# A three-part decoder layer: the next group's LayerNorm and gates placed inside the last value heads, the last group written out with the tail's loads, attention scores in PSUM

### Which function is being tuned?

```python
def reference(x, ctx, ...):                  # x, ctx: (16, 128, 256) f32
    x = x + gated_delta_net(layernorm(x))    # 16 key heads, 32 value heads, head size 128
    x = x + cross_attention(layernorm(x), ctx)
    return x + bitlinear_ffn(layernorm(x))   # 256 -> 1024 -> 256

def gated_delta_net(h):
    qkv = silu(causal_conv(h @ W_qkv, 4 taps)); z = h @ W_z; b = h @ W_b; a = h @ W_a
    beta = sigmoid(b); g = -exp(A_log) * softplus(a + dt_bias)
    # per head, over the 128 positions:
    #   S = S * exp(g_t); delta = beta_t * (v_t - k_t S); S += k_t delta; o_t = q_t S
    return (rmsnorm(o) * norm_gamma * sigmoid(z)) @ W_out

def cross_attention(q, kv):                  # per position: the softmax runs over 16 HEADS
    Q = q @ Wq.T + bq; K = kv @ Wk.T + bk; V = kv @ Wv.T + bv       # reshaped to (.., 16, 16)
    w = softmax(einsum('bshd,bsgd->bshg', Q, K))
    return einsum('bshg,bsgd->bshd', w, V) @ Wo.T + bo
```

### What was edited?

(1) x of the next group is loaded into a tile of its own (`xin`, over the first value heads' part of `gam`), and its LayerNorm, transposes, split and gates stand between the operations of the last two value heads and the output, on every engine; x is loaded a second time into `xg` for seeding. The gate matmuls take one unsplit f32 copy `xT` in place of the two parts. (2) The loop over groups has 3 rounds and the fourth group is written out; in it the tail's weights, inputs and residuals of the first four sequences are loaded ahead of the last store of x1. (3) The tail's scores `sc` lie in PSUM bank 3, one buffer instead of two; the attention sum moves from bank 3 to the second half of bank 2, beside the value projection.

```diff
-        xn, o = view(0, GB, D)
-        ab_e, o = view(o, GB, HV)
-        ab_y, o = view(o, GB, HV)
-        ab_a, o = view(o, GB, HV)
-        ab_l, o = view(o, GB, HV)
-        gm0, o = view(o, 8, P)
-        gm1, o = view(o, 8, P)
-        gm = [gm0, gm1]
-        assert o <= 4224
+        spare = gam[:, 0:8].rearrange("p h b t -> p (h b t)")
+        xin = spare[:, 0:GB * D].rearrange("p (b d) -> p b d", b=GB)
+        xn = spare[:, GB * D:2 * GB * D].rearrange("p (b d) -> p b d", b=GB)
+        xT = spare[:, 2 * GB * D:3 * GB * D].rearrange("p (k n) -> p k n", k=DK)
+        ab_e, ab_y, ab_a, ab_l = [spare[:, 3 * GB * D + i * GB * HV:3 * GB * D + (i + 1) * GB * HV]
+                                  .rearrange("p (b n) -> p b n", b=GB) for i in range(4)]
+        gm = [view(0, 8, P)[0], view(3200, 8, P)[0]]
...
+        TURN = (2, 4)
+        ABP = bank(5)[:, 0:GB * 2 * HV].rearrange("p (b n) -> p b n", b=GB)
...
-            with sp.Fori(0, NG) as g:
+
+            def group(g, final):
                 sp.wait_ge(group_open, g + 1)
                 apart(sp)
                 sp.wait_ge(st_x1, 16 * (g + 1))
-                sp.dma_start(xg[:, :, :], x[bass.ds(g * GB, GB)].rearrange("b p d -> p b d")).then_inc(ld_x, 16)
+                load_x(xg, g, ld_xg)
...
+                    if u == NU - 4 and not final:
+                        load_x(xin, g + 1, ld_x)
+                if final:
+                    phase_d_sync_early(nc, sp, DV, x1_dram, ctx_in, Wq, Wk, Wv, Wo, bq, bk, bv, bo, w1, w2)
...
+            with sp.Fori(0, NG - 1) as g:
+                group(g, False)
+            group(NG - 1, True)
...
+                if not final:
+                    ln_root(g + 1)
...
+            def turned(g):
                 act.wait_ge(xn_tr, g + 1)
+                apart(act)
                 for k in range(DK):
-                    nc.scalar.copy(xh[:, k, :], bank(k)).then_inc(xh_ready, 1)
...
+                if not final:
+                    turned(g + 1)
                 round_out(n0 + NU - 2, 0, NU // 2 - 1)
                 squares(n0 + NU - 1)
                 round_out(n0 + NU - 1, 1, NU // 2 - 1)
+                if not final:
+                    gate_logs(g + 1)
...
-                unit(n0 + NU - 1, KH - 1, 1, 0, 0, NU // 2 - 2, later=False, later2=False)
+                if not final:
+                    ln_stats(g + 1, range(0, 2))
+                w_open(KH - 1, n0 + NU - 1, 1)
+                onorm(n0 + NU - 3)
+                w_last(n0 + NU - 2, 0)
+                w_first(n0 + NU - 1, 1)
+                gated(n0 + NU - 3, 1, NU // 2 - 2)
+                if not final:
+                    ln_stats(g + 1, range(2, GB))
+                    ln_means(g + 1)
+                w_half(n0 + NU - 1, 1)
+                if not final:
+                    ln_apply(g + 1)
                 onorm(n0 + NU - 2)
                 w_last(n0 + NU - 1, 1)
                 gated(n0 + NU - 2, 0, NU // 2 - 1)
+                if not final:
+                    ln_low(g + 1)
                 onorm(n0 + NU - 1)
                 gated(n0 + NU - 1, 1, NU // 2 - 1)
+                if not final:
+                    gate_sum(g + 1)
                 dve.wait_ge(c_wo, n0 + NU + 2)
                 dve.wait_ge(c_low, 2 * (n0 + NU))
                 dve.wait_ge(c_ssq, n0 + NU)
                 nc.vector.tensor_copy(xg_flat, banks(0, 2)).then_inc(c_back, 1)
+                if not final:
+                    gate_decay(g + 1)
+                    gate_beta(g + 1)
                 dve.wait_ge(c_back, 3 * g + 3)
-                nc.vector.tensor_copy(xg_flat, banks(4, 2)).then_inc(group_open, 1)
...
+            def turn(g):
                 pe.wait_ge(xn_ready, GB * (g + 1))
+                apart(pe)
+                for k in range(DK):
+                    for b in range(GB):
+                        ins = nc.tensor.transpose(bank(TURN[k], GB, P)[:, b, :], xn[:, b, k * P:(k + 1) * P], ident[:, :])
+                ins.then_inc(xn_tr, 1)
...
+            def gate_rows(g):
+                pe.wait_ge(xh_ready, DK * (g + 1))
+                apart(pe)
                 for b in range(GB):
                     for k in range(DK):
-                        ins = nc.tensor.transpose(bank(k, GB, P)[:, b, :], xn[:, b, k * P:(k + 1) * P], ident[:, :])
-                ins.then_inc(xn_tr, 1)
-                pe.wait_ge(xl_ready, DK * (g + 1))
-                for b in range(GB):
-                    for k in range(DK):
-                        for part in (xh, xl):
-                            ins = nc.tensor.matmul(bank(2)[:, b * 2 * HV:(b + 1) * 2 * HV],
-                                                   part[:, k, b * P:(b + 1) * P].bitcast(F32), wab[:, k, :],
-                                                   start=(k == 0 and part is xh), stop=(k == DK - 1 and part is xl))
+                        ins = nc.tensor.matmul(ABP[:, b, :], xT[:, k, b * P:(b + 1) * P], wab[:, k, :],
+                                               start=(k == 0), stop=(k == DK - 1))
...
+                if not final:
+                    turn(g + 1)
                 step_a(last + 1, 0, this=False)
                 gtrans(last - 1)
                 outputs(last, 1)
                 wout(last - 2)
                 wout(last - 1)
+                if not final:
+                    gate_rows(g + 1)
...
-    T.sc = c.take(2, XH, XH)
+    T.sc = ps[:, 3, 0:D].rearrange("p (h g) -> p h g", h=XH)
...
+def phase_d_sync_early(nc, sp, T, x1_dram, ctx_in, Wq, Wk, Wv, Wo, bq, bk, bv, bo, w1, w2):
     P, DK = T.P, T.DK
     for i, m in enumerate((Wq, Wk, Wv, Wo)):
         sp.dma_start(T.w_raw[:, i], m.rearrange("(k p) n -> p k n", p=P)).then_inc(T.s_ld_w, 16)
     for i, m in enumerate((bq, bk, bv, bo)):
         sp.dma_start(T.bias[:, i], m.partition_broadcast(P)).then_inc(T.s_ld_w, 16)
 
+    for t in range(2):
+        sp.dma_start(T.x1[:, t], x1_dram[t]).then_inc(T.s_ld[t], 16)
+        sp.dma_start(T.cx[:, t], ctx_in[t]).then_inc(T.s_ld[t], 16)
+    sp.dma_start(T.w1_raw, w1.rearrange("(k p) n -> p k n", p=P)).then_inc(T.s_ld_f, 16)
+    sp.dma_start(T.w2_raw, w2.rearrange("(k p) n -> p k n", p=P)).then_inc(T.s_ld_f, 16)
+    for t in range(2, BUFS):
+        sp.dma_start(T.x1[:, t], x1_dram[t]).then_inc(T.s_ld[t], 16)
+        sp.dma_start(T.cx[:, t], ctx_in[t]).then_inc(T.s_ld[t], 16)
+    for t in range(BUFS):
+        sp.dma_start(T.xr[:, t], x1_dram[t]).then_inc(T.s_ldr[t], 16)
+
+
+def phase_d_sync(nc, sp, T, x1_dram, ctx_in):
...
-            v.tensor_tensor(T.sc[:, i], T.sc[:, i], T.rden[:, i].unsqueeze(2).to_broadcast([P, XH, XH]),
+            v.tensor_tensor(T.sc, T.sc, T.rden[:, i].unsqueeze(2).to_broadcast([P, XH, XH]),
                             ALU.mult).then_inc(T.s_den, 1)
             dve.wait_ge(T.s_den, 3 * t)
             dve.wait_ge(T.s_v, t)
             if whole or s >= 2:
                 dve.wait_ge(T.s_acc, t - 1)
+            if not whole and s == 1:
+                dve.wait_ge(st_x1, nstored)
...
+            if live(T, s, -1, whole):
+                dve.wait_ge(T.s_p2, t)
+            v.tensor_reduce(T.sc, T.prod1[i], X, ALU.add).then_inc(T.s_sc, 1)
             dve.wait_ge(T.s_sc, t + 1)
-            v.tensor_reduce(T.mx[:, i], T.sc[:, i], X, ALU.max).then_inc(T.s_mx, 1)
+            v.tensor_reduce(T.mx[:, i], T.sc, X, ALU.max).then_inc(T.s_mx, 1)
             dve.wait_ge(T.s_mx, t + 1)
-            v.tensor_tensor(T.sc[:, i], T.sc[:, i], T.mx[:, i].unsqueeze(2).to_broadcast([P, XH, XH]),
+            v.tensor_tensor(T.sc, T.sc, T.mx[:, i].unsqueeze(2).to_broadcast([P, XH, XH]),
                             ALU.subtract).then_inc(T.s_sub, 1)
...
+            pe.wait_ge(T.s_v, t + 2 if live(T, s, 1, whole) else T.NB)
             if whole or s >= 2:
                 pe.wait_ge(T.s_aT, t - 1)
             for k in range(DK):
                 for n in range(XH):
-                    ins = nc.tensor.matmul(ps[:, 3, k * P:(k + 1) * P],
+                    ins = nc.tensor.matmul(ps[:, 2, D + k * P:D + (k + 1) * P],
                                            T.prod2[:, n].rearrange("p h d -> p (h d)")[:, k * P:(k + 1) * P],
                                            ident[:, :], start=(n == 0), stop=(n == XH - 1))
...
-            nc.tensor.matmul(ps[:, 2, 0:D], T.pick, T.brow[:, 2 * D:3 * D], start=True, stop=False, skip_group_check=True)
...
+                if m == 2:
+                    if live(T, s, -1, whole):
+                        pe.wait_ge(T.s_aT, t)
+                    nc.tensor.matmul(ps[:, 2, 0:D], T.pick, T.brow[:, 2 * D:3 * D], start=True, stop=False,
+                                     skip_group_check=True)
```

More of the change, by code:

```diff
@@ L183, in decoder_layer @@
         ld_x = sem("ld_x")
+        ld_xg = sem("ld_xg")
         ld_wqk = [sem(f"ld_wqk{i}") for i in range(2)]
@@ L194, in decoder_layer @@
         masks = sem("masks")
-        conv_tr = sem("conv_tr")
         expA = sem("expA")
@@ L279, in decoder_layer @@
         LATE = 2
```

(109 more changed lines are left out.)

12 lines of the change are left out of this document (5 added, 7 removed).

### Where does the old version spend its time?

The page is one execution under the profiler, slowest core; times in us unless marked ns, Lnnn a source line. Parts: engine busy times, 40 slices in busy tenths (PEclk is TensorE's granted clock), DMA queues, the critical chain, the costliest instruction groups (busy, mean ns, idle before and its releaser), DMA issues.

```text
span 2640.2 us, 54501 instructions
## 1 busy us (share of the span) xinstructions
PE 2281.2 (86%) x16140; PEld 1708.4 (65%) x16157; DVE 1994.1 (76%) x2915; ACT 1396.1 (53%) x2917; POOL 1156.2 (44%) x1220
## 2 busy tenths in 40 slices
PE   6988999958988999959898999679889999478886
PEld 3864777745855777637746777448547777366774
DVE  4987787826986788638886878359878877499996
ACT  3747555515746555426475555247465555136565
POOL 0440556521621555404504565306306555388871
PEclk9989999969989999869899999789899999689997
DMA  0105121110132212101051212101241111300000
GB/s 24 44 29 184 43 63 60 58 43 23 39 111 98 64 56 64 49 25 40 22 189 44 64 57 62 49 16 40 79 137 51 61 62 52 101 21 23 26 15 15
DMA packets 168164, 151.87 MB, mean 58 GB/s; under 512 B 13584, under 2 KB 143184, under 8 KB 168080
## 3 DMA queue, kind: packets, MB, share of 16 engines
q1 hardware_dynamic: 165776, 148.69, 18.1%
q10 hardware_dynamic: 2304, 2.10, 0.2%
HBM read 112.98 MB, written 37.75 MB: 57 GB/s over the span
## 4 chain that ended last, share of the span: by engine, by line
PE 77%; DVE 8%; issue 5%; POOL 4%; ACT 3%; DMA 2%; SPq 1%; DVEq 0%; ACTq 0%; POOLq 0%
PE ps L983 13%; PE ps L1059 8%; PE ps L1071 8%; PE ps L1128 8%; PE ps L1115 6%; PE ps L1107 5%; PE ps L1085 5%; PE ps L999 5%; PE ps L975 4%; PE ps L1007 4%; PE ps L1121 3%; PE ps L1792 2%; PE ps L1080 2%; PE ps L964 1%; POOL qkm L1415 1%
## 5 line engine op out<-in xcount | busy, mean ns | idle before, releaser
L429 POOL TENSOR_TENSOR diag<-gam,kkm x224 | 163.1, 728 | 371.7 <-DVE kkm L766 323.6
L853 DVE SCALAR_TENSOR_TENSOR arena<-ps,convwb,arena 128x508 f32<-128x508 f32 (+2 forms) x384 | 284.1, 740 | 36.9 <-DVE arena L853 17.1
L482 POOL TENSOR_TENSOR gl<-arena,gh 128x512 fp32r<-128x512 f32 x128 | 163.3, 1276 | 268.9 <-ACT gh L654 268.9
L756 DVE SCALAR_TENSOR_TENSOR arena<-ps,convwb,arena 128x508 f32<-128x508 f32 (+2 forms) x384 | 255.7, 735 | 11.0 <-issue 9.2
L983 PE MATMUL ps<-xh,wh 128*128 128x512 f32 x512 | 222.1, 434 | 42.3 <-DVE arena L853 24.0
L654 ACT CAST gh<-arena 128x512 fp32r<-128x512 f32 x128 | 79.2, 619 | 328.1 <-DVE arena L889 328.1
L416 POOL TENSOR_TENSOR wl<-w_raw,wh 128x256 fp32r<-128x256 f32 x128 | 95.1, 743 | 309.5 <-ACT wh L543 309.5
L1071 PE MATMUL ps<-arena 32*32 32x224 f32 (+3 forms) x4096 | 218.8, 313 | 0.0
L983 PE MATMUL ps<-xl,wh 128*128 128x512 f32 x512 | 204.1, 399 | 0.0
L983 PE MATMUL ps<-xh,wl 128*128 128x512 f32 x512 | 202.1, 395 | 0.0
L877 DVE TENSOR_TENSOR arena<-arena,ps 32x512 f32<-32x512 f32 x128 | 88.9, 694 | 149.4 <-PE ps L1085 149.3
(11 more groups left out here) (238 smaller groups left out, 5827.5 us busy)
## 6 DMA issues: line engine op xcount, KB each, us to landing
w_raw<-in_L_attn_W_qkv SPq DMA_DIRECT2D x256, 128.0 KB, 2.4
zs_scratch<-diag SPq DMA_DIRECT2D x64, 512.0 KB, 2.9
arena<-zs_scratch SPq DMA_DIRECT2D x128, 256.0 KB, 2.8
wo<-in_L_attn_W_out SPq DMA_DIRECT2D x128, 128.0 KB, 2.1
diag<-in_L_attn_W_z SPq DMA_DIRECT2D x64, 128.0 KB, 2.6
w_raw<-in_L_attn_W_z SPq DMA_DIRECT2D x32, 128.0 KB, 2.4
zw<-in_L_attn_W_z SPq DMA_DIRECT2D x32, 128.0 KB, 2.3
arena<-in_x SPq DMA_DIRECT2D x4, 512.0 KB, 3.7
```

The source lines that it names most:

```text
L756: nc.vector.scalar_tensor_tensor(acc, bank(2 * i + part, GB, P)[:, :, 0:P - tap], convwb[:, tap, bass.ds(kh + part * KH, 1)], acc, ALU.mul ...
L853: nc.vector.scalar_tensor_tensor(acc, bank(2, GB, P)[:, :, 0:P - tap], convwb[:, tap, bass.ds(2 * kh + h + 2 * KH, 1)], acc, ALU.mult, ALU ...
```

### How fast was the old version?

| what | value |
|---|---|
| median of 3 executions | 2647.0 us (2646.78 to 2656.1) |
| the profiled execution's own time | 2641.91 us |
| its span in the profile | 2640.2 us |
| busy shares: TensorE / VectorE / ScalarE / GpSimd | 86% / 76% / 53% / 44% |
| mean granted TensorE clock | 0.926 |
| last value heads of group 1 (540 to 568 us): TensorE / VectorE busy | 17.96 / 7.44 us of 28, clock 0.65 |
| boundary between groups 1 and 2 (568 to 599 us) | 9.06 / 7.29 us of 31, clock 0.50 |
| entry into the tail (2268 to 2290 us) | 3.65 / 7.01 us of 22, DMA share 0.85 |
| two steps of the tail (2413 to 2450 us) | 30.62 / 34.92 us of 37, GpSimd 31.30 |

### What was expected?

Dependences across engines were taken to pace the value heads and VectorE to bound the tail. Boundaries 72, first group 3, entry 15 and tail steps 22 sum to 112 us saved: 2535 us, range 2508 to 2570.

### What happened to the run time?

Faster: a run takes 3.8% less time than it did.

The kernel after takes 2548.5 us (median of 4, 2546.4 to 2553.4) against 2649.2 us of before (median of 4): a ratio of 0.9618, 95% interval 0.9594 to 0.9642, about 100 us less. Its profiled execution spans 2546.4 us, 93.8 us less than that of before (whose profiled execution, 2641.9 us, lay 7 us under its median).

What follows compares the result with a forecast made beforehand.

Steps and rivals of the forecast that it cites:

- The group boundary: At three inner boundaries only the first gate product follows the last copy: 24 us saved each, 72 us.
- I count 6 us given back: Part of each boundary's 30.2 us not saved: small VectorE operations and the gate matmuls, which halve from 7.10 us.
- The first group: The first group's gate matmuls halve too, saving about 3 us.
- The entry into the tail: Before the tail's first statistics, 21.7 us of store and loads; 7 us of VectorE bias work stays: 15 us saved.
- The tail's steps: Score product and subtraction fall with scores in PSUM: 1.7 us a step, 27 over 16, 22 us after bank waits.
- The way to slower: Moved operations stretch the last heads, boundary gain lost; shared bank costs 5 us per tail step: about 2670 us; slower 0.02.

### Why was the prediction right, and where a term was mis-sized?

**Main cause of the outcome.** The kernel lost about 100 us (93.8 in the traces) for three reasons. The chain of store, load, LayerNorm and gates that stood alone between two groups was taken apart (53 us net over three boundaries). The tail's loads no longer stand alone ahead of the tail (14 us). And VectorE's score operations in the tail no longer wait for GpSimd (22 us over 15 steps and 2 behind them). Undone one at a time these cost 35.2 us (only the LayerNorm and gate work put back at the group's start, x still loaded early), 11.7 us (the tail's loads late) and 18.7 us (scores back in SBUF, the attention sum back in its own bank). The other 3 us are the first group's.

**The group boundary: mechanism right, the loss too small.** The forecast was that nothing but the first gate product would follow the last copy of a group, so that of 30.2 us all but 6 would be saved, 72 us over three. The wait between them did fall to 2.5 us at two boundaries and to nothing at the third. But the term was 53 us, 17.7 a boundary: of the 30.2 us 12.5 were not saved, not 6. This is the term that was mis-sized, "I count 6 us given back", argued from TensorE being idle a third of the time in the last value heads. Idle time on an engine is not a free place in its program, which has a fixed order: an inserted instruction that waits, or that runs when the chain wants the engine, pushes everything behind it, as the first two points show. At the first boundary 11.8 us are found:

- 2.9 us: TensorE's transposes of the next x stood ahead of the last head's third solve step and waited until 545.13 us for VectorE's LayerNorm, which waited for GpSimd's root. TensorE sat idle for 2.9 us with that solve step behind them; it started 7.6 us behind the second one (546.92 us), where it had been 3.1 us (543.78 in the kernel before).
- 3.4 us: the 16 gate matmuls (3.51 us) stood ahead of the transposes of the last head's output. Put behind them, where TensorE idles while VectorE, ScalarE and GpSimd make the last product, the last head's transposes came 3.0 to 3.4 us earlier at each boundary and the kernel took 2540.0 us, 8.5 us less.
- about 0.6 us in the last projection: its last six matmuls take 2.94 us, at a granted clock of 0.50, where they took 2.40 at 0.65.
- 2.5 us: VectorE's gap between the last copy and the next group's first product, at the loop's end (see the last section). The third boundary does not have it.
- 2.4 us: a new wait. Before, the first weights of a group landed while LayerNorm ran. Now the gate products start at once, and the weights' load stands in the queue behind the wait for the store of x1; ScalarE idles 13.5 us for them, with the decay exponentials behind it that TensorE needs. With these weights loaded first the stretch from the first gate product to the first projection fell from 34.4 to 32.6 us, at nearly the same granted clock (0.93 and 0.92). With this and the late gate matmuls together the kernel took 2527.6 us.

By the chain that ended last the last two points are one path: it runs from the copy through the store and the weights' load to the exponentials, past VectorE's gap.

Six microseconds were near what the inserted work takes from the last heads (6.9), but only half of that for the reason given: the gate matmuls, 3.5 us in the forecast, cost 3.4, while the rest was put down to small VectorE operations and was TensorE's transposes waiting. That the two came out alike is luck. And the forecast had left out what the earlier start of the group would run into, the wait for the weights and VectorE's gap.

**The first group: right.** 3 us forecast, 2.7 measured, since the gate matmuls are 16 instead of 32 (7.10 us in the first group too, then 3.66).

**The entry into the tail: right.** Forecast: 21.7 us of store and loads less 7 us of VectorE's bias work, 15 us. Measured 13.7, and with the loads put back behind the store 13.1 of it returned.

**The tail's steps: right, the mechanism too.** Forecast: the multiplication and subtraction of the scores fall from 1609 and 917 ns to about 415 ns with a PSUM operand, 27 us less, 5 us of it given back by waits on the bank that the attention sum now shares. Both fell to 432 ns, 1.7 us a step; the steps got 1.48 us shorter, 22.3 us in all. VectorE waits once for the attention sum, 5.2 us at the start of the tail; that is the size of the 5 us allowed. With scores and sum both moved back the wait is gone; which of the two moves makes it was not tried. What made the operations slow is seen in two pairs of rows of the kernel before, the timelines of GpSimd and of VectorE in one step:

```profile
2447.89 4.50 POOL L1426 TENSOR_TENSOR arena<-qkm 128x2048 f32<-128x2048 f32 x1 [0.36 <-DVE qkm L1680]
...
2452.85 4.72 POOL L1415 TENSOR_TENSOR qkm<-qkm,mhalf 128x1 f32<-128x1 f32 x1
```

```profile
2451.46 1.22 DVE L1630 TENSOR_TENSOR qkm<-qkm 128x256 f32<-128x256 f32 x1
2452.72 4.43 DVE L1637 TENSOR_TENSOR arena<-qkm 128x4096 f32<-128x4096 f32 x1
```

VectorE's 256-column product, with both operands in SBUF, takes 1.22 us and ends at 2452.68, just behind GpSimd's product (2452.39). Then the roles change: GpSimd's root of one column starts behind VectorE's 4096-column product, takes 4.72 us and ends 0.4 us after it. It is so in each step. Of the 32 score operations of the kernel before, 29 met a product of GpSimd, and all 29 ended 0.27 to 0.29 us behind its end, however early they had started; the three that met none took 424 to 426 ns. In the kernel after 28 of the 32 met one and took 431 to 433 ns all the same. So it is not that an operand in PSUM is read faster; it is that the operation no longer waits. The same holds the other way round: the root took 4.72 us in all 13 steps, and with the scores in PSUM its median is 0.57 us:

```profile
2289.95 0.57 POOL L1519 TENSOR_TENSOR qkm<-qkm,mhalf 128x1 f32<-128x1 f32 x1
```

The Trainium skill, "SBUF — State Buffer", section "Who interferes with whom", states that a VectorE instruction with two SBUF inputs contends with a GpSimd instruction that reads SBUF; it calls the port pair that the two engines share an exclusive lock, where the order of issue decides who blocks. The traces agree: 425 to 3532 ns for the product before, 431 to 433 ns after. With the scores put back in SBUF and the attention sum in its own bank, the step went back from 16.57 to 18.06 us and the product to 425 to 3533 ns.

**The way to slower: did not come.** It was that the shared bank would make each tail step wait 5 us and the last heads would stretch by all that was saved, about 2670 us. (By the forecast's own terms, 80 us of such waits less the 45 us that the other terms still save, it comes to about 2682 us.) The heads did stretch, by 6.9 us against 27.7 us saved at the same boundary, and the bank wait came once, not in each step.

### What carries over to other kernels?

When work is moved into an idle stretch, place each piece by the instruction in whose wait it fits on its own engine, not by the stretch's busy share: here one block of matmuls put behind four transposes instead of ahead of them was worth 8.5 us over three boundaries. When a long serial chain at a stage's start is taken away, look at what it used to hide, loads that were queued behind it above all. And where VectorE bounds a stage beside a busy GpSimd, look at the spread of its small two-operand instructions. If the slow ones all end at the same small distance behind a GpSimd instruction, as here, they wait for it, with no idle time shown; here one operand in PSUM ended that.

### What did the runs show of the hardware that was not expected?

VectorE loses 2.5 us at the back edge of the loop over groups (the jump from its end to its start): between the last copy of groups 1 and 2 and the next product it sits idle for nothing that the profile shows, and at the exit of the loop into the written-out last group it doesn't. Timeline of after, boundary of groups 2 and 3, then that of 3 and 4:

```profile
1118.81 1.22 DVE L1005 COPY arena<-ps 128x1024 f32<-128x1024 f32 x1 [0.51 <-PE ps L1286]
1122.47 2.36 DVE L794 TENSOR_TENSOR arena<-upto,gsc 128x1024 f32<-128x1024 f32 x2 [2.44 <-issue]
```

```profile
1671.13 1.22 DVE L1005 COPY arena<-ps 128x1024 f32<-128x1024 f32 x1 [0.52 <-PE ps L1286]
1672.27 2.35 DVE L794 TENSOR_TENSOR arena<-upto,gsc 128x1024 f32<-128x1024 f32 x2
```

In the kernel before, the first statistics come 8.3 us behind the copy, after the store and the load of x, so such a gap could not show. In the kernel after and its six variants VectorE's first instruction of the next group comes 1.7 to 2.5 us behind the copy at both back edges, and at once at the exit. In the kernel after the gap is not what ends last: the chain runs round it, through the store and the weights' load. With the weights loaded first it runs through it, and from the last copy to the first projection are 34.9 and 35.2 us at the back edges and 32.0 us at the exit.

The Trainium skill, "Runtime: NRT & Kernel Launch", section "Instruction fetch mechanics", says that a taken branch to a target outside the fetched window stalls the engine until it is fetched. The rows agree with that, and so do the queues that carry instructions. In the gap of the kernel after (573.8 to 576.4 us) they move two packets:

```profile
q8 instruction: 1, 0.02, 3.5%
q14 instruction: 1, 0.01, 1.3%
```

At the second back edge it is the same, and from 1667 to 1677 us, around the exit, they move none. Which engine a packet is for the profile doesn't say, and no run here tried the loop against unrolled groups, so the cause is argued, not shown.
